# A fused transformer block on one core: last residual through ACT and POOL, sums for both norms on ACT, new order on all engines

## The chip, the cores and the metric

The kernel runs on one core of a Trainium2 chip. The metric is the device time of one execution in microseconds, the median over the runs. The engines are PE (TensorE, matrix products), DVE (VectorE), ACT (ScalarE), POOL (GpSimd) and SP (SyncE, here only a DMA queue).

## The reference

x has 128 sequences of 32 tokens with 128 features; everything is float32. For each sequence a condition vector gives a scale and an offset. With LN(z) = (z - mean) / sqrt(var + 1e-5) over the features:

```
scale, offset = t_emb @ w_scale, t_emb @ w_offset          # one row for each sequence
h = LN(x) * scale + offset
q, k, v = h @ wq / sqrt(128), h @ wk, h @ wv               # 16 heads of 8
q, k = rotary(q), rotary(k)                                # q*cos + swapped(q)*sin
y = softmax(q k^T) v                                       # per sequence and head, 32 x 32
x = x + y @ wo
h2 = gelu((LN(x) * mlp_ln_scale) @ w1) @ w2                # 128 -> 512 -> 128
out = x + h2
```

## The kernel before

The 4096 tokens are 32 tiles of 128 tokens (4 sequences each); a step m is 4 tiles, so there are 8 steps, 0 to 7. A call f(m, lo, hi) works on tiles lo to hi of step m, f(m) on all four; steps 0 and 7 (`SPLIT`) are worked in two halves. Step m uses buffer m mod 2 of hT, qT, kT, k_spread, v_pad, v_diag and gelu.

A step passes through the engines in this order. Statistics of x give mean and variance: in steps 0 and 1 by DVE (`x_statistics`, `x_aggregate`, lines 329 to 339), in steps 2 to 7 by ACT as a sum and a sum of squares (`x_sums`, line 834, whose `Identity` also writes x1_sb, a copy that nobody reads). POOL makes 1/sigma from either (`x_inv_sigma`, `x_inv_sigma_sums`). ACT or POOL normalises (`normalise`, `normalise_pool`), PE transposes (`transpose_norm`, line 1006) into bank_t, DVE multiplies by the scale (`modulate`, 341), POOL or DVE adds the offset into hT (`add_offset`, `add_offset_dve`). PE projects q and k (`project_qk`, 1014) into bank_qk and v (`project_v`, 1026) into bank_o. DVE makes the cosine products and swaps partners (`cosine_products`, `swap_partners`), POOL or DVE finishes the rotation (`rotate`, `rotate_dve`). DMAs spread k (`place_k` on SP, `place_k_act` on ACT's queue, 4 DMAs each) and v (`place_v`) so that heads become blocks of larger products, in k_spread and v_diag, which have to be zeroed once.

Then for each half i (two tiles) of a step: PE's `logits(m, i)` (1033) into two chunks of bank_s, DVE's `shift` (maximum, and subtraction, 383), ACT's `exponentiate` (868), DVE's `transpose_exp` (394), PE's `weigh` (the value product, 1047), DVE's `divide` (399) and `transpose_y` (412). PE's `project_out` (1064) goes to bank_t, DVE adds x (`residual`, 418) into x1_sb. Second norm: DVE's `norm_statistics` and `norm_aggregate` (424, 431), POOL's `mlp_inv_sigma` and `mlp_normalise`, PE's `transpose_mlp_norm` (1071), ACT's `evict_nT`. MLP: PE's `hidden(m, c)` for four chunks into bank_s, ACT's `gelus(m, c)`, PE's `down(m, c)` accumulating in bank_o. Last, DVE's `mlp_residual` (438) adds bank_o into x1_sb, and SP stores (`store`).

bank_s serves logits and hidden, bank_o serves v and the second MLP product, bank_t the transposes and the output projection, so PE waits for semaphores before it writes a bank again. For bank_o after `down` that is `b_res`, which `mlp_residual` raises. ACT's exponential and gelu belong to different tables, and changing between them is an instruction of its own (`ACT_TABLE_LOAD`). `keep_busy(bank, n)` (994) is n products of zeros whose result nobody reads; the kernel before has one.

The order of the work is written out by hand: each of the five blocks is a list of calls with waits between them, and an engine executes its list strictly in order. The lists stand at lines 489 to 651 (DVE), 759 to 820 (POOL), 885 to 987 (ACT), 1096 to 1389 (PE) and 263 to 309 (SP).

Of the kernel before, what the change touches and what calls it, by code (L numbers as in the profile page):

```python
# [40 lines left out]


def build(nc, x, cond, w_scale, w_offset, wqk, wv, wo, ln_scale, w1, w2, rope, identity, out):
    ctx = ExitStack()
    with ctx:
# [266 lines left out]
        def _(dve):  # L312
# [143 lines left out]

            def mlp_normalise_dve(m, lo=0, hi=ST):
                dve.wait_ge(b_rstd, done(m, hi))
                after(dve, b_n, done(m, lo))
                after(dve, b_nT_ps, done(m - 1, hi))  # L460
# [974 lines left out]
```

## Time and profile before

| | before |
|---|---|
| median of 3 runs | 158.97 us (157.89 to 159.01) |
| the profiled execution | 160.32 us |
| its span, first to last instruction | 158.5 us |
| mean granted TensorE clock | 0.955 |
| busy: PE, DVE, POOL, ACT | 135.4, 131.8, 96.4, 88.3 us |
| ACT table loads | 16 of 1.28 us |
| last PE instruction ends, then one addition and the store | 155.7 us |

The profile is of one execution, so a sum over its instructions is a share of 160.32 us (158.5 of span and 1.8 around it), not of the median. Busy time is a union of overlapping instructions. PE's records are two for each float32 product. The granted clock of a stretch is that of TensorE as a share of 2.4 GHz; 0.50 is 1.2 GHz. Names of tiles in rows leave out buffer numbers, and some names are shared: x_sb stands for x1_sb too, w_sb for w2_sb, xn for xn2, mv for the second norm's.

### The profile page before, as it was taken

To read this page: it belongs to the slowest core of one execution; us is meant where nothing else is said; L and a number is where in the kernel's file an instruction comes from. 1 tells how busy PE (TensorE), PEld (TensorE's weight loads), DVE (VectorE), ACT (ScalarE), POOL (GpSimd) and SP (SyncE) were. 2 spreads that over 40 slices of the span, in tenths; PEclk is the share of its full clock that TensorE was granted. 3 is DMA by queue.
4 is the path that set the end of the run, shared out by engine and by line. 5 is a ranking of instruction groups with operands and counts; after the bars stand their busy time and mean duration, and the time that the engine had idled before them with its cause. 6 is when DMAs were issued, how large, how long until landed. Compare 5 with 4: busy or idle time off the path is not lost.

```text
span 158.5 us, 5598 instructions
## 1 busy us (share of the span) xinstructions
PE 135.4 (85%) x2110; PEld 97.8 (62%) x2110; DVE 131.8 (83%) x273; ACT 88.3 (56%) x213; POOL 96.4 (61%) x169
## 2 busy tenths in 40 slices
...
DMA packets 17786, 10.13 MB, mean 64 GB/s; under 512 B 2528, under 2 KB 16864, under 8 KB 17760
## 3 DMA queue, kind: packets, MB, share of 16 engines
...
q14 instruction: 9, 0.07, 0.2%
...
## 4 chain that ended last, share of the span: by engine, by line
PE 59%; DVE 14%; issue 7%; ACT 5%; ACTq 3%; DVEq 0%
PE bank_o L1090 16%; PE bank_s L1080 14%; PE bank_s L1042 7%; PE bank_qk L1060 6%; PE bank_qk L1019 6%; PE bank_t L1067 4%; DVE eT L397 3%; ACTq L854 3%; DVE neg_max L387 2%; PE bank_o L1029 2%; PE bank_t L1074 2%; ACT expd L871 2%; ACT xn L830 2%; DVE swap_qk L370 2%; DVE shifted L390 2%
## 5 line engine op out<-in xcount | busy, mean ns | idle before, releaser
L1090 PE MATMUL bank_o<-w_sb,gelu 128*128 128x128 f32 x256 | 33.2, 278 | 0.0
L1080 PE MATMUL bank_s<-nT,w1s_sb 128*128 128x512 f32 (+1 forms) x80 | 32.2, 518 | 0.8 <-ACT nT L876 0.8
L1090 PEld LDWEIGHTS bank_o<-w_sb,gelu 128*128 128x128 f32 x256 | 30.9, 192 | 2.5 <-issue 1.6
L882 ACT ACTIVATE gelu<-bank_s 128x512 f32<-128x512 f32 (+1 forms) x40 | 19.6, 511 | 12.6 <-PE bank_s L1080 7.5
L871 ACT ACTIVATE expd<-shifted 128x1024 f32<-128x1024 f32 x16 | 16.7, 1055 | 15.1 <-DVE shifted L390 9.8
L725 POOL TENSOR_TENSOR sin_qk<-swap_qk,rope_sb 128x512 f32<-128x512 f32 (+1 forms) x14 | 16.8, 1200 | 8.9 <-issue 8.9
L397 DVE STREAM_TRANSPOSE eT<-expd 128x1024 f32<-128x1024 f32 x16 | 19.6, 1232 | 3.0 <-ACT expd L871 2.8
L390 DVE TENSOR_TENSOR shifted<-bank_s,neg_max 128x1024 f32<-128x1024 f32 x16 | 19.6, 1225 | 1.5
L387 DVE TENSOR_REDUCE neg_max<-bank_s 128x32 f32<-128x1024 f32 x16 | 19.3, 1206 | 1.3 <-PE bank_s L1042 1.1
L1042 PE MATMUL bank_s<-k_spread,qT 64*32 64x256 f32 x512 | 19.0, 413 | 1.2 <-DMA k_spread<-kT 1.2
L743 POOL TENSOR_SCALAR negm<-mv 128x4 f32<-128x4 f32 (+1 forms) x10 | 1.9, 193 | 29.1 <-DVE mv L435 29.0
L1019 PE MATMUL bank_qk<-hT,wqk_sb 128*128 128x512 f32 (+1 forms) x40 | 17.8, 585 | 1.6 <-DVE y_sb L407 1.6
L1080 PEld LDWEIGHTS bank_s<-nT,w1s_sb 128*128 128x128 f32 x80 | 13.7, 194 | 8.3 <-issue 7.9
L1060 PEld LDWEIGHTS bank_qk<-v_diag,eT 128*32 128x32 f32 x1024 | 11.6, 114 | 11.7 <-issue 9.2
L1060 PE MATMUL bank_qk<-v_diag,eT 128*32 128x36 f32 x1024 | 13.6, 205 | 4.5 <-DVE cos_qk L378 2.0
L876 ACT ACTIVATE nT<-bank_t 128x512 f32<-128x512 f32 (+1 forms) x10 | 5.1, 508 | 17.6 <-issue 8.8
L755 POOL TENSOR_SCALAR xn<-x_sb,negm,rstd 128x128 f32<-128x128 f32 x30 | 14.2, 485 | 0.8
L1042 PEld LDWEIGHTS bank_s<-k_spread,qT 64*32 64x32 f32 x512 | 8.6, 112 | 7.5 <-issue 4.1
L1019 PEld LDWEIGHTS bank_qk<-hT,wqk_sb 128*128 128x128 f32 x40 | 8.6, 232 | 7.1 <-issue 6.1
L441 DVE TENSOR_TENSOR x_sb<-bank_o,x_sb 128x512 f32<-128x512 f32 (+1 forms) x10 | 5.7, 570 | 7.9 <-PE bank_o L1090 7.8
L864 ACT ACTIVATE v_pad<-bank_o 128x512 f32<-128x512 f32 (+1 forms) x10 | 5.1, 507 | 12.5 <-issue 11.6
L1067 PE MATMUL bank_t<-wo_sb,yT 128*128 128x128 f32 x64 | 9.5, 288 | 2.8 <-ACT nT L876 1.5
...
## 6 DMA issues: line engine op xcount, KB each, us to landing
...
```

Of the source, the lines that this page charges most:

```text
L387: nc.vector.tensor_reduce(top, src, axis=AX_X, op=ALU.max, negate=True).then_inc(s_max[i], 1)
L390: nc.vector.tensor_tensor(shifted[i][:, :].rearrange("p (r n k) -> p r n k", r=K_GROUPS, k=SEQ), src, top.unsqueeze(3).to_broadcast([P, K_ ...
L397: nc.vector.transpose(eT[i][:, :], expd[i][:, :]).then_inc(s_eT[i], 1)
L725: nc.gpsimd.tensor_tensor(sin_qk[at].rearrange("p (b l) -> p b l", l=SEQ), swap_qk[at].rearrange("p (b l) -> p b l", l=SEQ), rope_sb[:, 1, ...
L871: nc.scalar.activation(expd[i][:, :], shifted[i][:, :], ACT.Exp).then_inc(s_exp[i], 1)
L882: nc.scalar.activation(gelu[m % 2][:, c, cols(lo, hi)], bank_s[:, c, cols(lo, hi)], ACT.Gelu_apprx_tanh).then_inc(b_g, hi - lo)
L1019: last = nc.tensor.matmul(bank_qk[:, at:at + n], wqk_sb[:, P * j:P * (j + 1)], hT[m % 2][:, cols(lo, hi)], start=True, stop=True)
L1042: last = nc.tensor.matmul(bank_s[SEQ * b:SEQ * (b + 1), K_GROUPS * i + r, K_SLOTS * SEQ * t:K_SLOTS * SEQ * (t + 1)], qT[u][rows, c:c + SE ...
L1060: last = nc.tensor.matmul(dst, eT[i][:, at:at + SEQ], v_diag[u][:, 2 * i + t, :, SLOTS * j + g, :], start=True, stop=True)
L1067: last = nc.tensor.matmul(bank_t[:, DIM * t:DIM * (t + 1)], yT[:, P * t:P * (t + 1)], wo_sb[:, :], start=True, stop=True)
L1080: nc.tensor.matmul(bank_s[:, c, cols(lo, hi)], w1s_sb[:, P * c:P * (c + 1)], nT[:, cols(lo, hi)], start=True, stop=True).then_inc(b_h, hi ...
L1090: last = nc.tensor.matmul(bank_o[:, DIM * t:DIM * (t + 1)], gelu[m % 2][:, c, P * t:P * (t + 1)], w2_sb[:, c, :], start=(c == 0 and t == l ...
```

## The change

- Both sums of the second norm in steps 1 to 6 are made by ACT (`x1_sums`: a square and an identity for each tile, each with an accumulated sum) in place of DVE's `norm_statistics` and `norm_aggregate`; POOL makes 1/sigma of them in `mlp_inv_sigma_sums`. x's own sums in step 1 go to ACT too (`XA` now begins at 1). The sums' scaling by 1/128 moves into ACT's instruction, which saves POOL an instruction and a wait in each.
- The last residual of steps 1 to 6 is split: ACT copies bank_o into `mlp_out` (`take_mlp_out`), POOL adds it into x1_sb (`mlp_residual_pool`). PE's waits for bank_o are then for the copy (`s_taken`) in place of the sum (`b_res`).
- v_diag[0] is zeroed by ACT (`zero_v_act`), k_spread[1]'s second half by DVE instead of POOL. w1 is scaled by ACT.
- Tiles are normalised elsewhere: of step 0 by POOL (first half) and DVE (second), of step 3 by POOL, of step 7's first half by DVE, of its second norm's first half by POOL. The last eviction of nT is DVE's.
- `keep_busy` stands in ten places of PE's list with 20 products in all, in place of one.
- All five lists are in a new order; ACT's has two table switches more, its list has 4 placements of k in place of 6, SP's list 16 in place of 14, and the stores of steps 1 to 6 stand behind the last `place_v`.

The diff, with the functions and the lists up to the first value product of step 2 (DVE's a little further):

```diff
 SPLIT = (0, 7)
-XA = (2, 3, 4, 5, 6, 7)
...
+RESULTS_OUT = (1, 2, 3, 4, 5, 6)
+XA = (1, 2, 3, 4, 5, 6, 7)
+XB = (1, 2, 3, 4, 5, 6)
...
+def sums_done(m, hi=ST):
+    return ST * sum(n in XB for n in range(m)) + (hi if m in XB else 0)
+def aggregated(m, hi=ST):
+    return ST * sum(n not in XB for n in range(m)) + (hi if m >= 0 and m not in XB else 0)
+def mean_of_residual(m, t):
+    if m in XB:
+        return mean_1[:, ST * m + t:ST * m + t + 1]
+    return mv[:, t, 0:1]
+def mlp_taken(m, hi=ST):
+    return ST * sum(n in RESULTS_OUT for n in range(m)) + (hi if m in RESULTS_OUT else 0)
...
 place_v(2)
 place_v(3)
+place_k(3, 0)
+place_k(3, 1)
+place_k(4, 1)
+store(0, 0, 2)
+store(0, 2, 4)
 place_v(4)
-place_k(4, 0)
-store(0, 0, 2)
-place_k(4, 1)
+place_v(5)
 place_k(5, 1)
 place_k(5, 0)
-place_v(5)
 place_k(6, 0)
-store(0, 2, 4)
+place_k(6, 1)
 place_v(6)
+place_k(7, 0, 0, 2)
 place_k(7, 1, 0, 2)
-place_k(7, 0, 0, 2)
 place_k(7, 1, 2, 4)
 place_k(7, 0, 2, 4)
 place_v(7, 0, 2)
-store(1)
 place_v(7, 2, 4)
-for m in range(2, 7):
+for m in range(1, 7):
     store(m)
 store(7, 0, 2)
 store(7, 2, 4)
...
                             x1_sb[:, k, :], ALU.add).then_inc(b_res, hi - lo)
+def normalise_dve(m, lo=0, hi=ST):
+    dve.wait_ge(s_rstd, done(m, hi))
+    after(dve, s_xn, done(m, lo))
+    after(dve, s_xnT, done(m - 1, hi))
+    for t in range(lo, hi):
+        n = ST * m + t
+        last = nc.vector.tensor_scalar(xn[:, t, :], x_sb[:, n, :], negm_x[:, n:n + 1],
+                                       rstd_x[:, n:n + 1], ALU.add, ALU.mult)
+    last.then_inc(s_xn, hi - lo)
+def evict_nT_dve(m, lo=0, hi=ST):
+    dve.wait_ge(b_nT_ps, done(m, hi))
+    after(dve, b_nT, done(m, lo))
+    after(dve, b_h, chunks_done(m - 1, hi))
+    nc.vector.tensor_copy(nT[:, cols(lo, hi)], bank_t[:, cols(lo, hi)]).then_inc(b_nT, hi - lo)
...
 set_constants()
 set_warm()
+zero_k_dve(1, 1)
+x_statistics(0, 0, 2)
+x_aggregate(0, 0, 2)
+x_statistics(0, 2, 4)
 zero_k_dve(0, 0)
-x_statistics(0, 0, 2)
-x_statistics(0, 2, 4)
-x_aggregate(0, 0, 2)
 x_aggregate(0, 2, 4)
-x_statistics(1)
-x_aggregate(1)
 copy_modulation()
 modulate(0, 0, 2)
 dve.wait_ge(s_mod, 2)
 add_offset_dve(0, 0, 2)
+normalise_dve(0, 2, 4)
+swap_partners(0, 0)
 modulate(0, 2, 4)
 add_offset_dve(0, 2, 4)
 cosine_products(0, 0)
-swap_partners(0, 0)
 rotate_dve(0, 1, 0, 2)
+swap_partners(0, 1)
+modulate(1)
+cosine_products(0, 1)
+add_offset_dve(1)
+rotate_dve(0, 1, 2, 4)
 rotate_dve(0, 0, 0, 2)
-swap_partners(0, 1)
-cosine_products(0, 1)
-modulate(1)
-add_offset_dve(1)
-rotate_dve(0, 0, 2, 4)
-rotate_dve(0, 1, 2, 4)
 modulate(2)
+swap_partners(1, 0)
+cosine_products(1, 0)
 shift(0, 0)
-cosine_products(1, 0)
-swap_partners(1, 0)
 swap_partners(1, 1)
+cosine_products(1, 1)
 transpose_exp(0, 0)
-cosine_products(1, 1)
 shift(0, 1)
 divide(0, 0)
 modulate(3)
 transpose_exp(0, 1)
 residual(0, 0, 2)
 norm_statistics(0, 0, 2)
-shift(1, 1)
+norm_aggregate(0, 0, 2)
 divide(0, 1)
-norm_aggregate(0, 0, 2)
-transpose_y(0, 2, 4)
 shift(1, 0)
-transpose_exp(1, 1)
 cosine_products(2, 0)
 swap_partners(2, 0)
+shift(1, 1)
+transpose_y(0, 2, 4)
 cosine_products(2, 1)
 swap_partners(2, 1)
+transpose_exp(1, 1)
 transpose_exp(1, 0)
 residual(0, 2, 4)
 divide(1, 1)
 divide(1, 0)
 norm_statistics(0, 2, 4)
+modulate(4)
 norm_aggregate(0, 2, 4)
 transpose_y(1)
-modulate(4)
+swap_partners(3, 0)
 cosine_products(3, 0)
-swap_partners(3, 0)
+swap_partners(3, 1)
 cosine_products(3, 1)
+shift(2, 1)
 residual(1)
-swap_partners(3, 1)
-shift(2, 1)
-modulate(5)
-norm_statistics(1)
 shift(2, 0)
 mlp_residual(0, 0, 2)
 transpose_exp(2, 1)
 transpose_exp(2, 0)
-norm_aggregate(1)
+modulate(5)
+divide(2, 1)
+divide(2, 0)
+shift(3, 0)
+swap_partners(4, 0)
+cosine_products(4, 0)
 shift(3, 1)
-divide(2, 0)
-divide(2, 1)
-shift(3, 0)
+cosine_products(4, 1)
 transpose_y(2)
-transpose_exp(3, 1)
-cosine_products(4, 0)
-swap_partners(4, 0)
+mlp_residual(0, 2, 4)
 swap_partners(4, 1)
 transpose_exp(3, 0)
-cosine_products(4, 1)
 residual(2)
-mlp_residual(0, 2, 4)
+transpose_exp(3, 1)
+modulate(6)
...
         offT[:, first:first + batches].unsqueeze(2).to_broadcast([P, batches, SEQ]),
         ALU.add).then_inc(s_hT, hi - lo)
+def mlp_inv_sigma_sums(m, lo=0, hi=ST):
+    k = tiles(m, lo, hi)
+    n = sums_done(m, hi)
+    pool.wait_ge(b_sums, 2 * n)
+    after(pool, b_n, done(m - 1, hi))
+    nc.gpsimd.tensor_tensor(msq_1[:, lo:hi], mean_1[:, k], mean_1[:, k], ALU.mult).then_inc(b_moments, hi - lo)
+    nc.gpsimd.tensor_scalar(sqeps_1[:, lo:hi], sumsq_1[:, k], 1.0 / DIM, EPS, ALU.mult,
+                            ALU.add).then_inc(b_moments, hi - lo)
+    pool.wait_ge(b_moments, 2 * n)
+    nc.gpsimd.tensor_tensor(veps[:, lo:hi], sqeps_1[:, lo:hi], msq_1[:, lo:hi],
+                            ALU.subtract).then_inc(b_veps, hi - lo)
+    pool.wait_ge(b_veps, done(m, hi))
+    nc.gpsimd.tensor_tensor(rstd[:, lo:hi], veps[:, lo:hi], half_neg[:, lo:hi],
+                            ALU.pow).then_inc(b_rstd, hi - lo)
+def mlp_residual_pool(m, lo=0, hi=ST):
+    k = tiles(m, lo, hi)
+    pool.wait_ge(s_taken, mlp_taken(m, hi))
+    nc.gpsimd.tensor_tensor(x1_sb[:, k, :], mlp_out[:, cols(lo, hi)].rearrange("p (t d) -> p t d", d=DIM),
+                            x1_sb[:, k, :], ALU.add).then_inc(b_res, hi - lo)
...
 for t in range(lo, hi):
-    last = nc.gpsimd.tensor_scalar(xn2[:, t, :], x1_sb[:, ST * m + t, :], negm[:, t:t + 1],
-                                   rstd[:, t:t + 1], ALU.add, ALU.mult)
+    last = nc.gpsimd.tensor_scalar(xn2[:, t, :], x1_sb[:, ST * m + t, :], mean_of_residual(m, t),
+                                   rstd[:, t:t + 1], ALU.subtract, ALU.mult)
 last.then_inc(b_n, hi - lo)
...
-zero_v(0)
-zero_k_pool(1, 1)
+zero_k_pool(0, 1)
+zero_k_pool(1, 0)
 x_inv_sigma(0, 0, 2)
+normalise_pool(0, 0, 2)
 x_inv_sigma(0, 2, 4)
-x_inv_sigma(1)
-zero_k_pool(0, 1)
+x_inv_sigma_sums(1)
 x_inv_sigma_sums(2)
 normalise_pool(2)
 zero_v(1)
+rotate(0, 0, 2, 4)
 x_inv_sigma_sums(3)
-zero_k_pool(1, 0)
 rotate(1, 1)
+normalise_pool(3)
 pool.wait_ge(s_mod, 2)
 add_offset(2)
-scale_w1()
 rotate(1, 0)
 add_offset(3)
-x_inv_sigma_sums(4)
 mlp_inv_sigma(0, 0, 2)
 mlp_normalise(0, 0, 2)
+x_inv_sigma_sums(4)
+rotate(2, 1)
 x_inv_sigma_sums(5)
-rotate(2, 1)
 rotate(2, 0)
 mlp_inv_sigma(0, 2, 4)
+mlp_normalise(0, 2, 4)
+rotate(3, 1)
+x_inv_sigma_sums(6)
 add_offset(4)
-rotate(3, 1)
-mlp_normalise(0, 2, 4)
 rotate(3, 0)
-x_inv_sigma_sums(6)
-mlp_inv_sigma(1)
+normalise_pool(6)
+mlp_inv_sigma_sums(1)
 mlp_normalise(1)
...
-                             accum_out=sum_x[:, t:t + 1]).then_inc(s_sums[m], 1)
+        nc.scalar.activation(x1_sb[:, t, :], x_sb[:, t, :], ACT.Identity, scale=-1.0 / DIM,
+                             accum_out=negm_x[:, t:t + 1]).then_inc(s_sums[m], 1)
+def x1_sums(m, lo=0, hi=ST):
+    act.wait_ge(s_x1, done(m, hi))
+    if m in XA:
+        act.wait_ge(s_sums[m], 2 * hi)
+    for t in range(ST * m + lo, ST * m + hi):
+        nc.scalar.activation(square_x[:, t, :], x1_sb[:, t, :], ACT.Square,
+                             accum_out=sumsq_1[:, t:t + 1]).then_inc(b_sums, 1)
+        nc.scalar.activation(x_sb[:, t, :], x1_sb[:, t, :], ACT.Identity, scale=1.0 / DIM,
+                             accum_out=mean_1[:, t:t + 1]).then_inc(b_sums, 1)
+def take_mlp_out(m, lo=0, hi=ST):
+    act.wait_ge(b_o, done(m, hi))
+    after(act, b_res, done(m - 1, hi))
+    nc.scalar.activation(mlp_out[:, cols(lo, hi)], bank_o[:, cols(lo, hi)], ACT.Copy).then_inc(s_taken, hi - lo)
+def zero_v_act(u):
+    nc.scalar.activation(v_diag[u][:, :, :, :, :].rearrange("p t b h c -> p (t b h c)"),
+                         zero_sb[:, 0:1].to_broadcast([P, ST * TILE_BATCHES * V_BLOCK]),
+                         ACT.Copy).then_inc(s_vzero[u], 1)
+def scale_w1_act():
+    act.wait_ge(s_mlp_w, 3 * LANDED)
+    nc.scalar.activation(w1s_sb[:, :], w1_sb[:, :], ACT.Copy, scale=lns_sb[:, 0:1]).then_inc(s_w1s, 1)
...
-act.wait_ge(s_const, 2)
+act.wait_ge(s_const, 3)
+zero_v_act(0)
 load_table(ACT.Exp, 0)
-normalise(0, 0, 2)
-normalise(0, 2, 4)
-load_table(ACT.Exp, 1)
+x_sums(1)
 x_sums(2)
+evict_v(0, 0, 2)
 normalise(1)
-place_k_act(0, 0, 0, 2)
-evict_v(0, 0, 2)
+place_k_act(0, 1, 0, 2)
+evict_v(0, 2, 4)
 x_sums(3)
 place_k_act(0, 1, 2, 4)
-evict_v(0, 2, 4)
-normalise(3)
 exponentiate(0, 0)
+x_sums(7, 0, 2)
+evict_v(1)
 place_k_act(1, 1)
 exponentiate(0, 1)
+x_sums(5)
 x_sums(4)
-evict_v(1)
-exponentiate(1, 1)
-x_sums(5)
-x_sums(6)
+scale_w1_act()
+x_sums(7, 2, 4)
 evict_nT(0, 0, 2)
 exponentiate(1, 0)
+evict_v(2)
+exponentiate(1, 1)
+gelus(0, 0, 0, 2)
+gelus(0, 1, 0, 2)
+gelus(0, 2, 0, 2)
 normalise(4)
-evict_v(2)
-place_k_act(2, 0)
-x_sums(7, 0, 2)
-gelus(0, 0, 0, 2)
+evict_v(3)
+load_table(ACT.Gelu_apprx_tanh, 1)
+gelus(0, 3, 0, 2)
+x_sums(6)
+evict_nT(0, 2, 4)
+gelus(0, 0, 2, 4)
+gelus(0, 1, 2, 4)
 normalise(5)
-evict_v(3)
-gelus(0, 1, 0, 2)
-place_k_act(3, 1)
-gelus(0, 2, 0, 2)
-gelus(0, 3, 0, 2)
 exponentiate(2, 1)
-evict_nT(0, 2, 4)
 exponentiate(2, 0)
-gelus(0, 0, 2, 4)
+x1_sums(1)
+gelus(0, 2, 2, 4)
...
+keep_busy(bank_s[:, 3, :], 5)
 modulation()
 transpose_norm(0, 0, 2)
+keep_busy(bank_s[:, 3, :], 2)
+pe.wait_ge(s_mod, 2)
+pe.wait_ge(s_attn_w, 3 * LANDED)
+project_qk(0, 0, 2)
 pe.wait_ge(s_hs, done(0, 2))
 transpose_norm(0, 2, 4)
 pe.wait_ge(s_mod, 2)
-pe.wait_ge(s_attn_w, 3 * LANDED)
-project_qk(0, 0, 2)
+project_v(0, 0, 2)
+keep_busy(bank_s[:, 3, :], 2)
 project_qk(0, 2, 4)
 pe.wait_ge(s_hs, done(0))
 transpose_norm(1)
-pe.wait_ge(s_mod, 2)
-project_v(0, 0, 2)
+keep_busy(bank_s[:, 3, :], 1)
+pe.wait_ge(s_vp, done(0, 2))
+project_v(0, 2, 4)
+keep_busy(bank_s[:, 3, :], 1)
 pe.wait_ge(s_hs, done(1))
 transpose_norm(2)
-pe.wait_ge(s_vp, done(0, 2))
-project_v(0, 2, 4)
-logits(0, 0)
 pe.wait_ge(s_swap, done(0))
 pe.wait_ge(s_cos, done(0))
 project_qk(1)
+logits(0, 0)
+keep_busy(bank_s[:, 3, :], 1)
+pe.wait_ge(s_vp, done(0))
+project_v(1)
+keep_busy(bank_s[:, 3, :], 2)
 logits(0, 1)
 pe.wait_ge(s_hs, done(2))
-transpose_norm(3)
+keep_busy(bank_t, 4)
 pe.wait_ge(s_swap, done(1))
 pe.wait_ge(s_cos, done(1))
 weigh(0, 0)
-pe.wait_ge(s_vp, done(0))
-project_v(1)
+transpose_norm(3)
+pe.wait_ge(s_vp, done(1))
+project_v(2)
 pe.wait_ge(s_wo_w, LANDED)
 pe.wait_ge(s_hs, done(3))
 project_out(0, 0, 2)
-pe.wait_ge(s_shift[1], 1)
-logits(1, 1)
 weigh(0, 1)
 pe.wait_ge(s_shift[0], 1)
 logits(1, 0)
 pe.wait_ge(s_y[0], 1)
 pe.wait_ge(s_y[1], 1)
 project_qk(2)
+pe.wait_ge(s_shift[1], 1)
+logits(1, 1)
 pe.wait_ge(s_x1, done(0, 2))
 transpose_mlp_norm(0, 0, 2)
-pe.wait_ge(s_vp, done(1))
-project_v(2)
+pe.wait_ge(s_w1s, 1)
+pe.wait_ge(s_shift[0], 2)
+hidden(0, 0, 0, 2)
+hidden(0, 1, 0, 2)
+pe.wait_ge(s_vp, done(2))
+keep_busy(bank_o, 1)
+project_v(3)
+pe.wait_ge(s_shift[1], 2)
+hidden(0, 2, 0, 2)
+hidden(0, 3, 0, 2)
+pe.wait_ge(s_swap, done(2))
+pe.wait_ge(s_cos, done(2))
+keep_busy(bank_qk, 1)
 pe.wait_ge(b_nT, done(0, 2))
 project_out(0, 2, 4)
-pe.wait_ge(s_swap, done(2, 2))
-pe.wait_ge(s_cos, done(2, 2))
 weigh(1, 1)
-pe.wait_ge(s_swap, done(2))
-pe.wait_ge(s_cos, done(2))
 weigh(1, 0)
 pe.wait_ge(s_x1, done(0))
 transpose_norm(4)
-pe.wait_ge(s_w1s, 1)
-pe.wait_ge(s_shift[0], 2)
-hidden(0, 0, 0, 2)
+pe.wait_ge(s_vp, done(3))
+down(0, 0, 0, 2)
 pe.wait_ge(s_y[0], 2)
 pe.wait_ge(s_y[1], 2)
 project_qk(3)
+pe.wait_ge(b_g, CHUNKS * done(0, 0) + 8)
+logits(2, 1)
 pe.wait_ge(s_hs, done(4))
+transpose_mlp_norm(0, 2, 4)
+down(0, 1, 0, 2)
+hidden(0, 0, 2, 4)
+hidden(0, 1, 2, 4)
+pe.wait_ge(b_nT, done(0))
 project_out(1)
-pe.wait_ge(s_shift[1], 2)
-logits(2, 1)
-pe.wait_ge(s_vp, done(2))
-project_v(3)
-hidden(0, 1, 0, 2)
+pe.wait_ge(b_g, CHUNKS * done(0, 2) + 4)
+logits(2, 0)
+down(0, 2, 0, 2)
+down(0, 3, 0, 2)
 pe.wait_ge(s_x1, done(1))
 transpose_norm(5)
-pe.wait_ge(s_vp, done(3))
-down(0, 0, 0, 2)
-pe.wait_ge(b_g, CHUNKS * done(0, 0) + 4)
-logits(2, 0)
 pe.wait_ge(s_shift[1], 3)
-hidden(0, 2, 0, 2)
-hidden(0, 3, 0, 2)
-pe.wait_ge(s_hs, done(5))
-transpose_mlp_norm(0, 2, 4)
-down(0, 1, 0, 2)
-down(0, 2, 0, 2)
-down(0, 3, 0, 2)
-pe.wait_ge(b_g, CHUNKS * done(0, 0) + 8)
-logits(3, 1)
-pe.wait_ge(s_shift[0], 3)
-hidden(0, 0, 2, 4)
+hidden(0, 2, 2, 4)
 pe.wait_ge(b_res, done(0, 2))
 project_v(4)
-hidden(0, 1, 2, 4)
+pe.wait_ge(s_swap, done(3, 2))
+pe.wait_ge(s_cos, done(3, 2))
+weigh(2, 1)
 pe.wait_ge(s_swap, done(3))
 pe.wait_ge(s_cos, done(3))
 weigh(2, 0)
-pe.wait_ge(s_vp, done(4))
-down(0, 0, 2, 4)
-pe.wait_ge(b_g, CHUNKS * done(0, 2) + 4)
+pe.wait_ge(s_shift[0], 3)
 logits(3, 0)
-weigh(2, 1)
-pe.wait_ge(s_shift[1], 4)
-hidden(0, 2, 2, 4)
 hidden(0, 3, 2, 4)
...
```

## Rows read from the trace of the kernel before

**Rows 1.** The page's first part: busy us (share of the span) and instructions per engine.
```profile
PE 135.4 (85%) x2110; PEld 97.8 (62%) x2110; DVE 131.8 (83%) x273; ACT 88.3 (56%) x213; POOL 96.4 (61%) x169
```

**Rows 2.** Table by stretches: us, busy us of each engine, PEclk, DMA share, GB/s.
```profile
30.00:35.00 5.00, 3.66 (x69) 2.08 (x72) 3.71 (x8) 3.88 (x18) 2.71 (x5) 0.50 0.07 18
70.00:80.00 10.00, 10.00 (x172) 6.72 (x171) 9.66 (x26) 7.87 (x19) 7.63 (x11) 1.00 0.11 31
```

**Rows 3.** The chain that ended last, at full clock: start us, us, what.
```profile
62.90 0.76 PE bank_qk L1060 x52
...
72.77 0.71 PE bank_qk L1060 x59
...
77.63 0.44 PE bank_t L1011 x4
...
78.07 1.72 PE bank_qk L1019 x4
...
80.68 0.89 PE bank_t L1067 x8
...
81.57 1.79 PE bank_o L1090 x16
...
83.80 1.02 PE bank_s L1042 x32
...
153.91 1.80 PE bank_o L1090 x16
```

**Rows 4.** The same chain, in the stretches of low clock.
```profile
31.50 1.19 PE bank_t L1067 x4
...
32.69 1.97 PE bank_s L1042 x32
...
45.98 1.19 PE bank_qk L1060 x64
```

**Rows 5.** Timeline of DVE: start us, us, engine line op out<-in xcount [idle before].
```profile
1.68 1.76 DVE L321 MEMSET k_spread<- 128x2048 f32 x1 [0.38 <-issue]
...
56.17 0.86 DVE L428 BATCH_NORM_STATS2 stats<-x_sb 128x6 f32<-128x128 f32 x4
...
60.19 2.46 DVE L397 STREAM_TRANSPOSE eT<-expd 128x1024 f32<-128x1024 f32 x2 [0.37 <-ACT expd L871]
...
62.57 0.34 DVE L435 BATCH_NORM_AGGREGATE mv<-stats 128x2 f32<-128x6 f32 x4
...
87.95 0.69 DVE L441 TENSOR_TENSOR x_sb<-bank_o,x_sb 128x512 f32<-128x512 f32 x1
...
116.03 0.41 DVE L474 TENSOR_TENSOR sin_qk<-swap_qk,rope_sb 128x256 f32<-128x256 f32 x1
...
144.71 0.60 DVE L462 TENSOR_SCALAR xn<-x_sb,negm,rstd 128x128 f32<-128x128 f32 x2
```

**Rows 6.** Waits up to 62 us: who for whom: us in total, times, longest.
```profile
DVE eT L397 <- ACT expd L871: 1.7, 3, 0.9
```

**Rows 7.** Timeline of ACT and its DMA queue, 40 to 52 us.
```profile
40.57 0.29 ACT L837 ACTIVATE square_x<-x_sb 128x128 f32<-128x128 f32 x1
...
41.16 0.29 ACT L837 ACTIVATE square_x<-x_sb 128x128 f32<-128x128 f32 x1
...
46.23 2.44 ACTq L854 DMA_DIRECT2D k_spread<-kT  x4
...
50.02 1.28 ACT L882 ACT_TABLE_LOAD   x1
...
51.32 0.38 ACT L882 ACTIVATE gelu<-bank_s 128x256 f32<-128x256 f32 x1
```

**Rows 8.** Groups by line and shape: busy us, mean ns of one, idle before.
```profile
L871 ACT ACTIVATE expd<-shifted 128x1024 f32<-128x1024 f32 x16 | 16.7, 1055 | 15.1 <-DVE shifted L390 9.8 <-issue 5.3
...
L882 ACT ACTIVATE gelu<-bank_s 128x512 f32<-128x512 f32 x24 | 13.7, 597 | 7.0 <-issue 4.4 <-PE bank_s L1080 2.5
...
L737 POOL TENSOR_TENSOR kT<-cos_qk,sin_qk 128x512 f32<-128x512 f32 x6 | 7.6, 1271 | 1.0 <-POOL sin_qk L725 0.8 <-DVE cos_qk L378 0.2
```

More of the change, by code:

```diff
@@ L318, in set_constants @@
                 nc.vector.memset(half_neg[:, :], -0.5).then_inc(s_const, 1)
+                nc.vector.memset(zero_sb[:, :], 0.0).then_inc(s_const, 1)
             def zero_k_dve(u, g):
@@ L425, in norm_statistics @@
                 dve.wait_ge(s_x1, done(m, hi))
-                after(dve, b_mv, done(m - 1, hi))
+                after(dve, b_mv, aggregated(m - 1, hi))
                 for t in range(lo, hi):
@@ L455, in add_offset_dve @@
                     ALU.add).then_inc(s_hT, hi - lo)
[L457 to L460, printed above, removed]
-                for t in range(lo, hi):
-                    last = nc.vector.tensor_scalar(xn2[:, t, :], x1_sb[:, ST * m + t, :], negm[:, t:t + 1],
-                                                   rstd[:, t:t + 1], ALU.add, ALU.mult)
-                last.then_inc(b_n, hi - lo)
             def rotate_dve(m, j, lo=0, hi=ST):
@@ L874, in evict_nT @@
                 act.wait_ge(b_nT_ps, done(m, hi))
+                after(act, b_nT, done(m, lo))
                 after(act, b_h, chunks_done(m - 1, hi))
@@ L1217, in _ @@
             weigh(3, 0)
-            pe.wait_ge(b_res, done(0))
-            project_v(5)
-            pe.wait_ge(s_x1, done(2))
-            transpose_norm(6)
+            weigh(3, 1)
+            pe.wait_ge(b_g, CHUNKS * done(0) + ST * 2)
+            logits(4, 0)
+            pe.wait_ge(b_g, CHUNKS * done(0) + ST * 3)
+            logits(4, 1)
             pe.wait_ge(s_y[0], 4)
```

392 lines of the change are left out of this document (197 added, 195 removed).

## The prediction

> **What bounds the kernel now.** I read the page's busy shares first. PE, the tensor engine, leads with 135.4 us, DVE, the vector engine, has 131.8, POOL 96.4 and ACT 88.3 [rows 1]. The table by stretches of time then shows two different kernels in one span: from 30 to 35 us PE is busy 3.66 of 5 us at the lower of its two clock levels (granted 0.50, 1.2 GHz), from 70 to 80 us it is busy all of 10 us at the full 2.4 GHz [rows 2]. The chain of waits says the same: from 62.90 us, where the first value product of step 2 starts, nearly every link is PE, to 155.71 us [rows 3].
>
> So I keep accounts by PE. Its work at full clock is a sum of pieces [rows 3]: a transpose of a step 0.44, the q/k projection 1.72 (a step's four hidden chunks, as wide, 3.44), v or output projection 0.89, a pair of tiles' logits 1.02 and value product 0.71, the second MLP product 3.58 (1.79 for two chunks). A step is 0.44 x 2 + 1.72 + 0.89 x 2 + 2.04 + 1.42 + 3.44 + 3.58 = 14.9, eight steps 118.9. The program's lateness is the time minus the work done by then. At 62.90 the pieces ahead in PE's list add to 30.8 (4 q/k, 5 v and 2 output projections, 6 transposes, 7 logits, 4 value products, 6 half chunks of hidden, 4 of the second product, a half transpose, the modulation's 0.3), so it is 32.1 late; at 155.71 it is 155.7 - 118.9 = 36.8 late. What comes before 62.90 costs 32 us, what comes behind only 4.7. Relieving DVE helps only where PE waits for it, mostly in the first third.
>
> **The change, part by part.** Each item is summed against the profiled execution (160.32 us, span 158.5); its difference is then taken off the median 158.97.
>
> (a) DVE's list up to the exp transposes of step 2, which end at 62.65 [rows 5]. Out go statistics and aggregate of x for step 1 (like 0.86 and 0.34 [rows 5], 1.2 together), one sine rotation of step 0 (two instructions of 0.41, some 0.9 with the gap), and, moved behind this point, the modulate of step 5 (as wide as the 0.69 of the addition) and the statistics of step 1 (0.86): 3.65. In comes the normalisation of two tiles, 0.60. In comes also a memset of 1.76, but between the two halves' statistics in the first 7 us, when DVE only waits for POOL, ACT and PE to bring the first half back; I cost it at nothing, and at 1.76 if that cover is gone. Work on the path: 3.65 - 0.60 = 3.05 less. Walking the new lists of all engines from these durations, the transposes end at 59.0, 3.6 earlier: 0.6 comes from waits, of which DVE has 1.7 for the exponential alone [rows 6]. Bounds: 3.05 - 1.76 = 1.3 and, with the slow clock below gone, 5.2.
>
> (b) The clock. 19 more dummy matmuls of 256 columns are put into PE's gaps (20 of 0.43 at full clock, 8.6 us, against one), nearly all before 50 us. On the chain, 4 products took 1.19 instead of 0.44, 32 logits 1.97 instead of 1.02, 64 value products 1.19 instead of 0.71 [rows 3, 4]: 2.2 us. Part of it is in (a) already, so I add nothing; ends 0 and 2.2. Where they stand behind a wait they can delay the next real piece; four of them ahead of the first value product would take 1.7, or 3.4 at 1.2 GHz, in a gap that is 2.6 in my walk.
>
> (c) The first value product of step 2 is now that of the half transposed first: one exp transpose, 2.46 / 2 = 1.2 earlier [rows 5].
>
> (d) By then PE's new list has done one piece of logits less (1.02) and one half chunk of hidden more (0.43): 0.6 lost.
>
> (e) From there on DVE loses, for steps 2 to 6, statistics and aggregates (5 x 1.2), the aggregate of step 1, six residuals of 0.69 (4.1) and, net of what it takes on, smaller items of some 1: over 11 us. PE is full there, so that is slack, not time: only the 4.7 us of lateness gained behind 62.90 can shrink. My walk has PE waiting once, about 1.5 us, for the y transpose of step 2, which stands behind both shifts of step 3, and no more for DVE after it; I take 3.9 instead of 4.7, 0.8 gained (ends -1 and 3).
>
> (f) ACT. The two sums of a tile take 0.59 (start to start of the squares [rows 7]), a step 2.35. It gains 7 steps of that (16.5), six copies like the 0.60 of gelu [rows 8] (3.6), the zeros (2304 columns, by 1024 in 1.06 [rows 8] about 2.4, before its first tile can be normalised), w1's scaling (0.6) and two table switches (2.6); it loses 10 tiles of normalising and two placements in its queue, 2.44 each by the one shown [rows 7]. A middle step holds exp 2.1, gelu 2.4, two evictions 1.2, sums 2.35, copy 0.6 and 2 to 3 table loads of 1.28: 11.2 to 12.5 against PE's 14.9. I cost it at nothing; the cover is some 2.4 us per step.
> A gelu starts at 51.32, 0.02 us after the table load of 50.02 has ended [rows 7]: a switch costs 1.28 here. The Trainium skill (ScalarE: Activation LUTs, "What ACT_TABLE_LOAD costs") sets about 1.38 us of draining beside those 1.28, which would speak against this change's two more switches; by it the 18 loads would cost ACT 25 us more, and a middle step would fill up to PE's 14.9, so that the third rival below would be the likeliest. The trace does not bear it out.
>
> (g) POOL takes six additions of 1.27 [rows 8] (7.6), two offsets, eight normalised tiles and two half rotations net, and gives up two memsets and a scaling: about 107 us in all. PE no longer waits for the addition, only for ACT's copy, before the next product or v projection may write the bank; queued behind each addition on POOL are a rotation or the next normalisation, due several us later in my walk. Nothing. SP gets two placements more (2.44 each) and the stores of steps 1 to 6 behind everything; SP waits anyway and the last store stays the last. Nothing, 1 at worst.
>
> Sum: 3.6 + 1.2 - 0.6 + 0.8 = 5.0. A walk on paper leaves out the small handoffs between engines; I take 1.0 off. **4.0 us less**: span 154.5, time 158.97 - 4.0 = 155.0.
>
> **Rivals.**
> First, the walk holds in full and the clock stays up: 5.0 plus part of (b), 5 to 6.5 less, 152.5 to 154. For it: PE's own work, 118.9, leaves room, and DVE falls to about 119. Against: the walk has no handoffs in it, and DVE alone has some 1.7 us of waits for the exponential before 62 us [rows 6].
> Second, no gain beyond 1%: the clock still falls in the gaps, the fillers delay real pieces by about a us, the memset counts (1.3 instead of 3.6), the 1.5 us wait of (e) is doubled. 1.3 + 1.2 - 0.6 - 1.5 + about 0.5 is 0.9: 158.1. For it: from 70 us PE is full [rows 2], so most of DVE's relief is worth nothing.
> Third, slower: the sums of the residual, 2.35 us in one block, stand ahead of an exponential, gelu or copy that DVE or PE waits for. Steps 1 to 6 have one such block each, and ACT does it the moment the residual is ready. If each block pushes what stands behind it past its due time by 1 us, 6 us are lost and the 4.0 becomes 2.0 slower: 161. It decides from 4.0 / 6 = 0.7 us a block. For it: copy and sums come between exponentials; a table load may stand in front. Against: 2.4 us of spare time a step, and an exponential that DVE waits for only 1.7 us up to 62 us now [rows 6], with as many sums on ACT there.
>
> **How the numbers follow.** Forecast 155.0, alone 154 to 157: 0.54. First rival 0.22, second 0.14, third 0.10. A measurement of this kernel tells about 1%, 1.6 us, from no change. Range 152.8 to 158.2: it takes in the first rival but its end and the second nearly whole, and leaves out the slower one. Faster by over 1%: 0.54 + 0.22 = 0.76; within 1%: 0.14; slower: 0.10.
>
> **What would show it.** Right: the first value product of step 2 starts at 58 to 59.5 us instead of 62.9; PE's logits and q/k projections of steps 0 and 1 last 1.02 and 1.72, not double; PE idles less than 1 us in any 10 behind 80 us; DVE's busy time is near 119 with its gaps now in the second half; ACT's near 109. Wrong: (a) falls if that value product still starts behind 61; (b) if pieces at 1.2 GHz remain on the chain; (e) if PE waits for DVE or ACT repeatedly behind 75 us; (f) if an exponential or gelu starts late right behind a block of sums, with PE idle at that time; (g) if PE waits for the copy.

## The result, and the profile after

The changed kernel takes 157.04 us (median of 4 runs, 156.88 to 157.16), the kernel before 158.99 (157.89 to 159.09): ratio 0.989, 95% interval 0.985 to 0.994. The gain is 1.95 us where 4.0 were forecast. The profiled execution lies on its median (157.05 us, span 155.2), while that of before lay 1.3 above its own (160.32). Executions that fell in a second, slower state of the chip are left out of the times and ratios below.

Page of the changed kernel, busy us and instructions (before: [rows 1]):

```profile
PE 138.7 (89%) x2148; PEld 101.3 (65%) x2148; DVE 121.2 (78%) x210; ACT 109.0 (70%) x327; POOL 117.3 (76%) x182
```

DVE gives up 10.6 us and ACT takes 20.7, as forecast (109). POOL takes 20.9, where the prediction's 107 stood for 11. Timeline of PE in the changed kernel (start us, us, what, idle before and its releaser): the first value product of step 2, and behind it every wait of over 0.3 us:

```profile
56.46 0.78 PE L1139 MATMUL bank_qk<-v_diag,eT 128*32 128x36 f32 x64 [0.28 <-DVE eT L427]
...
103.28 0.63 PE L1153 MATMUL bank_t<-ident,xn 128*128 128x128 f32 x4 [1.26 <-POOL xn L787]
...
115.96 0.71 PE L1108 MATMUL bank_o<-wv_sb,hT 128*128 128x128 f32 x4 [0.34 <-ACT mlp_out L898]
...
119.79 0.63 PE L1153 MATMUL bank_t<-ident,xn 128*128 128x128 f32 x4 [1.40 <-POOL xn L787]
```

Kept by the prediction's account (time minus PE's work done at full clock), the changed kernel is 26.3 us late at 56.46, against 32.1 at 62.90 before: 5.8 won. It is 28.6 late at 100.6 and 33.5 at the end of PE's list (152.4), against 36.8 before. So the lead has grown to over 6 us by 100 us, and some 3 are lost again between 100 and 125. The table by stretches has them as PE's idle time, 1.26 and 1.74 us (us, then busy us of PE, PEld, DVE, ACT, POOL, the granted clock, DMA share, GB/s):

```profile
100.00:110.00 10.00, 8.74 (x218) 6.13 (x216) 6.89 (x15) 4.74 (x10) 7.10 (x8) 1.00 0.20 51
110.00:120.00 10.00, 8.26 (x146) 6.16 (x139) 9.50 (x9) 8.95 (x25) 9.12 (x14) 1.00 0.10 26
```

POOL's timeline from 111 us to the wait at 119.79 shows no idle time of weight, but one item of 3.13 us:

```profile
111.72 1.28 POOL L748 TENSOR_TENSOR x_sb<-mlp_out,x_sb 128x512 f32<-128x512 f32 x1
112.96 0.73 POOL L759 TENSOR_TENSOR sin_qk<-swap_qk,rope_sb 128x256 f32<-128x256 f32 x1
113.85 0.72 POOL L771 TENSOR_TENSOR kT<-cos_qk,sin_qk 128x256 f32<-128x256 f32 x1 [0.17 <-POOL sin_qk L759]
...
115.39 1.03 POOL L742 TENSOR_TENSOR rstd<-veps,half_neg 128x4 f32<-128x4 f32 x1
116.52 3.13 POOL L787 TENSOR_SCALAR xn<-x_sb,mean,rstd 128x128 f32<-128x128 f32 x4
```

That is the second norm's normalisation. Groups of the changed kernel (line, operation, count, busy us, mean ns), the two norms beside each other:

```profile
L787 POOL TENSOR_SCALAR xn<-x_sb,mean,rstd 128x128 f32<-128x128 f32 x24 | 18.8, 796 | 0.6
L683 POOL TENSOR_SCALAR xn<-x_sb,negm_x,rstd_x 128x128 f32<-128x128 f32 x16 | 7.7, 499 | 0.4 <-PE bank_t L1090 0.4
L787 POOL TENSOR_SCALAR xn<-x_sb,mv,rstd 128x128 f32<-128x128 f32 x8 | 6.3, 798 | 0.3
```

and the second norm's in the kernel before:

```profile
L755 POOL TENSOR_SCALAR xn<-x_sb,negm,rstd 128x128 f32<-128x128 f32 x30 | 14.2, 485 | 0.8
```

Same shape, same type, same engine. Before, the mean is negated once and the tile is made with ALU.add and ALU.mult, 0.49 us; now it is ALU.subtract and ALU.mult, 0.80 us. Over 32 tiles that is 10 us of POOL, as much as lies between 107 and 117.

### The profile page after: what moved, and what is told of

Same layout as the page of the kernel before. It is cut to its first block and busy times, and to the rows that moved or that the text cites. A ratio compares the mean times of both kernels' runs of the same rounds, so it can differ in the third digit from the quotient of the medians.

```text
span 155.2 us, 5747 instructions
## 1 busy us (share of the span) xinstructions
PE 138.7 (89%) x2148; PEld 101.3 (65%) x2148; DVE 121.2 (78%) x210; ACT 109.0 (70%) x327; POOL 117.3 (76%) x182
## 5 line engine op out<-in xcount | busy, mean ns | idle before, releaser
L759 POOL TENSOR_TENSOR sin_qk<-swap_qk,rope_sb 128x512 f32<-128x512 f32 (+1 forms) x16 | 18.2, 1139 | 4.0 <-issue 3.0
L787 POOL TENSOR_SCALAR xn<-x_sb,mean,rstd 128x128 f32<-128x128 f32 x24 | 18.8, 796 | 0.6
L1121 PE MATMUL bank_s<-k_spread,qT 64*32 64x256 f32 x512 | 16.8, 381 | 0.6 <-DMA k_spread<-kT 0.6
L1098 PE MATMUL bank_qk<-hT,wqk_sb 128*128 128x512 f32 (+1 forms) x40 | 15.7, 518 | 0.9 <-DVE hT L497 0.7
L408 DVE TENSOR_TENSOR cos_qk<-bank_qk,rope_sb 128x512 f32<-128x512 f32 x16 | 10.8, 676 | 2.2 <-POOL qT L771 2.0
L890 ACT ACTIVATE square_x<-x_sb 128x128 f32<-128x128 f32 x24 | 7.2, 299 | 7.6 <-DVE x_sb L450 7.6
L400 DVE STREAM_SHUFFLE swap_qk<-bank_qk 128x512 f32<-128x512 f32 x16 | 11.7, 735 | 0.0
L1108 PEld LDWEIGHTS bank_o<-wv_sb,hT 128*128 128x128 f32 x64 | 8.2, 191 | 3.9 <-DVE x_sb L471 1.5
L1146 PEld LDWEIGHTS bank_t<-wo_sb,yT 128*128 128x128 f32 x64 | 8.5, 191 | 3.5 <-issue 3.4
L1098 PEld LDWEIGHTS bank_qk<-hT,wqk_sb 128*128 128x128 f32 x40 | 7.0, 190 | 5.8 <-issue 4.8
```

The lines of the kernel that those rows point to most:

```text
L759: nc.gpsimd.tensor_tensor(sin_qk[at].rearrange("p (b l) -> p b l", l=SEQ), swap_qk[at].rearrange("p (b l) -> p b l", l=SEQ), rope_sb[:, 1, ...
L787: last = nc.gpsimd.tensor_scalar(xn2[:, t, :], x1_sb[:, ST * m + t, :], mean_of_residual(m, t), rstd[:, t:t + 1], ALU.subtract, ALU.mult)
L1098: last = nc.tensor.matmul(bank_qk[:, at:at + n], wqk_sb[:, P * j:P * (j + 1)], hT[m % 2][:, cols(lo, hi)], start=True, stop=True)
L1121: last = nc.tensor.matmul(bank_s[SEQ * b:SEQ * (b + 1), K_GROUPS * i + r, K_SLOTS * SEQ * t:K_SLOTS * SEQ * (t + 1)], qT[u][rows, c:c + SE ...
```

## The experiments

**The adding form back (e1_add, e9_add_again).** Everything else stays:

```diff
-    nc.scalar.activation(x_sb[:, t, :], x1_sb[:, t, :], ACT.Identity, scale=1.0 / DIM,
+    nc.scalar.activation(x_sb[:, t, :], x1_sb[:, t, :], ACT.Identity, scale=-1.0 / DIM,
                          accum_out=mean_1[:, t:t + 1])
...   # mlp_inv_sigma, for steps 0 and 7: negm = -mean, as before
-                                   rstd[:, t:t + 1], ALU.subtract, ALU.mult)
+                                   rstd[:, t:t + 1], ALU.add, ALU.mult)
```

> The changed kernel with POOL's second normalisation written as addition of the negated mean and multiplication again, in place of subtraction and multiplication (ACT's sums are scaled by -1/128; in steps 0 and 7 the negation on POOL comes back, 0.2 us each). Theory P (the subtracting form costs POOL 0.80 us a tile against 0.45, 1.3 us a step, and makes PE wait twice between 100 and 120 us): a tile takes 0.45 to 0.49, POOL's busy time falls from 117 by 10 us, PE's waits of 1.3 and 1.4 us for the normalised tiles go, and the time falls by 2 to 3 us, to 154.0 to 155.0. Rival Q (the tile is slow because POOL and another engine get in each other's way, whatever the operation): a tile still takes 0.8 us and the time stays at 157.0. Rival R (POOL is late, but something else is right behind it, the residual's path or k's rotation of step 7): tiles 0.45, time within 0.7 of 157.0.

Measured: 153.11 us (ratio to before 0.962, 0.956 to 0.967). Again on another chip:

> The changed kernel with the adding form on POOL once more, as the base of the two kernels with extra vector work and to see how firm its lead is. Theory: 152.7 to 153.4 us, 3.5 to 4.3 less than the changed kernel's 157.0. Rival (part of the earlier 153.1 was luck of the executions): 154.5 or more.

Measured: 153.34 us (0.962, 0.956 to 0.968). Of the first of the two, the group; of the second, the same stretches and the first value product of step 2:

```profile
L789 POOL TENSOR_SCALAR xn<-x_sb,mean,rstd 128x128 f32<-128x128 f32 x24 | 10.4, 448 | 0.6
```

```profile
100.00:110.00 10.00, 10.00 (x231) 7.78 (x231) 8.86 (x17) 6.41 (x24) 6.51 (x8) 1.00 0.20 48
110.00:120.00 10.00, 10.00 (x210) 7.66 (x209) 9.37 (x12) 9.91 (x16) 6.26 (x12) 1.00 0.11 27
...
56.19 0.76 PE L1141 MATMUL bank_qk<-v_diag,eT 128*32 128x36 f32 x64 [0.20 <-DVE eT L428]
```

POOL is busy 107.2 and 107.6 us, the 107 of the prediction. The waits are gone, the lead at 56 us is about the same, and from there to the end (148.7) PE loses 3.8 us where the subtracting form loses 7.2. One word in POOL's instruction costs 3.7 to 3.9 us. The changed kernel itself ran on another chip, but its ratio to the kernel before on that chip (0.985 to 0.994) lies clear of both (0.956 to 0.968). This is the fastest version found, faster than both kernels.

**The subtracting form in the kernel before (e2_before_sub).** The 30 tiles on POOL and two on DVE take `ALU.subtract` of the mean; the negation goes.

> The kernel before with the subtracting form alone (the mean as it comes from DVE's aggregate, no negation on POOL; also in DVE's two tiles). Theory P: 30 tiles on POOL go from 0.45 to 0.80, POOL busy 96.4 + 10 - 2 = about 105; since POOL waits 29 us for the second norm's statistics there, the time moves by under 1 us, 159.0 to 160.0. Rival Q: the tiles stay at 0.45 to 0.5.

Measured: 165.78 us, ratio 1.035 (1.026 to 1.044); 819 ns a tile on POOL. DVE's two tiles take 344 ns each in either form, so it is POOL that is slow at this, not the form everywhere. My expectation of under 1 us missed. POOL has 59 idle us in it, so throughput was not the matter; it stands in the way from `residual` to `transpose_mlp_norm`. PE's waits name it, 5.6 us in all; two of the seven:

```profile
112.79 0.63 PE L1073 MATMUL bank_t<-ident,xn 128*128 128x128 f32 x4 [1.13 <-POOL xn L754]
...
123.27 0.63 PE L1073 MATMUL bank_t<-ident,xn 128*128 128x128 f32 x4 [0.83 <-POOL xn L754]
```

The first value product of step 2 is only 0.3 later (63.18), the last one of the program 5.5 (147.92 for 142.38).

**No fillers (e3_nofill), and narrow ones (e5_narrow).** e3 drops all `keep_busy` calls of the changed kernel, e5 keeps them with 32 columns each:

```diff
-    nc.tensor.matmul(bank[:, 0:256], warm[:, 0:DIM], warm[:, DIM:DIM + 256], start=True, stop=True)
+    nc.tensor.matmul(bank[:, 0:32], warm[:, 0:DIM], warm[:, DIM:DIM + 32], start=True, stop=True)
```

> The changed kernel without any of its 20 products of zeros. Theory C (they keep the clock up, which is worth the 2 us or more that the slow clock cost on the chain of the kernel before, and stand only in gaps): the granted clock falls below 1.00 in several stretches before 50 us, and the time rises by 1.5 to 3 us, to 158.5 to 160. Rival (the pieces at low clock are hidden by DVE, which is busy 9.6 of 10 us from 20 to 50 us): within 0.7 us of 157.0.

> The changed kernel with its 20 products of zeros in their places but 32 columns wide in place of 256, so that PE executes as many instructions in the same order while the fillers take an eighth of the time. Theory C (without the fillers the clock falls, and that costs the time): clock below 1.00 in several stretches, time near that of the kernel without fillers, 163 to 168. Rival S (the stalls of up to 2.4 us inside value products and logits that appeared without fillers hang on where instructions stand in PE's stream, not on the clock): no such stalls, 157 to 160.

Measured: e3 166.91 us (1.047, 1.040 to 1.055), e5 159.83 (1.004, 1.000 to 1.008), the changed kernel 157.04. e3 missed what I expected by 7 us. Its timeline of PE shows where, beside what the clock takes:

```profile
46.86 0.27 PE L1139 MATMUL bank_qk<-v_diag,eT 128*32 128x36 f32 x7 [1.13 <-issue]
...
64.10 0.26 PE L1139 MATMUL bank_qk<-v_diag,eT 128*32 128x36 f32 x4 [1.62 <-issue]
...
81.69 2.88 PE L1121 MATMUL bank_s<-k_spread,qT 64*32 64x256 f32 x64 [2.36 <-issue]
```

A group of like products stops in its middle (the third of the rows: ahead of a group) and waits for nothing that the profile knows; with a fourth stop of 0.69 at 98.86 these are 5.8 us, and behind each of the second and third PE runs at a lower granted clock (0.66 from 65 to 70 us, 0.76 from 80 to 85). The stops come 247 or 248 of PE's records apart (two records for each product). Neither the changed kernel nor e5 has them, though e5's fillers do almost no work. So 7 of the 10 us between e3 and the changed kernel go away with 20 short products in the list, and 3 need their width. For the latter the first q/k products show the clock (x4 counts records); e3, then e5, then the changed kernel:

```profile
8.97 2.05 PE L1098 MATMUL bank_qk<-hT,wqk_sb 128*128 128x256 f32 x4 [1.27 <-DVE hT L497]
...
18.55 3.17 PE L1098 MATMUL bank_qk<-hT,wqk_sb 128*128 128x512 f32 x4
```

```profile
8.99 2.05 PE L1098 MATMUL bank_qk<-hT,wqk_sb 128*128 128x256 f32 x4 [0.58 <-DVE hT L497]
...
18.35 1.88 PE L1098 MATMUL bank_qk<-hT,wqk_sb 128*128 128x512 f32 x4
```

```profile
8.76 1.10 PE L1098 MATMUL bank_qk<-hT,wqk_sb 128*128 128x256 f32 x4 [0.44 <-DVE hT L497]
...
16.66 1.88 PE L1098 MATMUL bank_qk<-hT,wqk_sb 128*128 128x512 f32 x4
```

What the stops are is not shown: the changed kernel runs through the same counts of products without one.

How much of the lead is clock shows in e5's first value product of step 2:

```profile
59.16 0.76 PE L1139 MATMUL bank_qk<-v_diag,eT 128*32 128x36 f32 x64 [0.29 <-DVE eT L427]
```

It comes 2.7 us behind the changed kernel's 56.46, and the only difference is the fillers' width.

**Fillers in the kernel before (e4_before_fill).** 22 of them in its gaps up to 46 us.

> The kernel before with 22 products of zeros in the gaps of its own PE list up to 46 us. Theory C: clock near 1.00 throughout, the first value product of step 2 starts 1 to 2.5 us earlier than at 62.9, and the time falls by 1 to 2.5 us, to 156.5 to 158. Rival (DVE's list sets the pace of the first 60 us whatever the clock): within 0.7 us of 159.0.

Measured: 160.07 us (1.006, 1.001 to 1.011), no gain; the profiled execution is at a granted clock of 1.00 instead of 0.955. The first value product of step 2 starts at 62.12 instead of 62.90:

```profile
62.12 0.77 PE L1060 MATMUL bank_qk<-v_diag,eT 128*32 128x36 f32 x64 [0.34 <-DVE eT L397]
```

The old order gets 0.8 us out of the fillers there: the item that it waits for is DVE's. But this kernel has stops too, which the kernel before does not have there, so 0.8 is not the price of the clock alone:

```profile
35.21 0.40 PE L1042 MATMUL bank_s<-k_spread,qT 64*32 64x256 f32 x1 [0.57 <-issue]
...
45.54 0.51 PE L1060 MATMUL bank_qk<-v_diag,eT 128*32 128x36 f32 x34 [0.78 <-issue]
```

At 44.27 DVE's list is 1.7 us ahead of the kernel before. The division that waits for the product with the second stop comes only 1.3 ahead, and another 0.5 goes in a longer wait for the exponential of step 2 (0.87 for 0.37). So 22 products more bring stops here, where 20 fewer bring them in the new order: what counts is where the products stand, and by which rule is open.

**Extra work on DVE (e11_pad_early, e12_pad_late).** Both are the adding form with 14 statistics of a constant tile, whose result nobody reads:

```diff
+def spare_statistics(lo, hi):
+    for k in range(lo, hi):
+        nc.vector.bn_stats(spare[:, k, :], warm[:, 0:DIM])
...   # early: behind rotate_dve(0, 1, 2, 4), divide(0, 0), cosine_products(3, 1)
...   # late: behind transpose_y(3), transpose_y(4), transpose_y(5)
```

> The adding form with 14 statistics of a constant tile (0.21 to 0.24 us each, 3.1 us in all) put back into DVE's list where the change took such work out, ahead of the exponential's transposes of step 2. Theory (DVE's list paces the program up to the first value product of step 2): that product starts 2.7 to 3.2 us later than the adding form's 55.7, and the time is 2 to 3.2 us longer. Rival (the fillers and PE's new order made the lead, and DVE has slack): it starts less than 1 us later, and the time is less than 1 us longer.

> The same 14 statistics, 3.1 us, but in the stretch where the prediction called DVE's relief slack: 5 behind the transpose of y of step 3, 5 of step 4, 4 of step 5. Theory (PE is full there, what DVE gives up is slack): less than 0.8 us longer than the adding form. Rival (one stage's late vector work delays PE although DVE is busy only 8 us of 10): 1.5 to 3 us longer.

Measured beside e9's 153.34: early 154.88, 1.5 longer; late 155.14, 1.8 longer. In e11 and in e12:

```profile
57.68 0.76 PE L1149 MATMUL bank_qk<-v_diag,eT 128*32 128x36 f32 x64 [0.20 <-DVE eT L429]
```

```profile
77.16 1.10 PE L1169 MATMUL bank_s<-nT,w1s_sb 128*128 128x512 f32 x2 [0.84 <-DVE shifted L422]
```

Both missed. Early, the 14 statistics (3.0 us) move the first value product of step 2 by 1.5 (57.68 against 56.19), half of what the theory said. Late, where I had called DVE's time slack, as much work costs as much (the two times overlap: 154.2 to 156.5 and 154.8 to 155.5): a shift comes 0.8 late with the statistics queued ahead of it, and the rest is lost in small waits between 100 and 120 us.

**The change's two moves undone one by one, in the adding form.** e7_dveres puts `mlp_residual` of steps 1 to 6 back into DVE's list (PE's waits are for `b_res` again), e8_dvestats the second norm's statistics (`XB = ()`).

> The adding form with the last residual of steps 1 to 6 back on DVE (no copy on ACT, no addition on POOL). Theory F (the move of the residual brings little, since DVE has room behind 80 us): time within 1 of 153.1, DVE busy 4 us more. Rival G (DVE is what PE waits for, or PE waits longer for bank_o): 154.5 or more.

> The adding form with the second norm's statistics of steps 1 to 6 back on DVE, right behind each residual (no sums on ACT). Theory H (DVE paces the program up to some 80 us, and 1.2 us a step count there fully): 155 to 157. Rival I (PE is full from 60 us, so DVE's 7 us more are hidden): within 1 of 153.1.

Measured: e7 160.04 us (1.006, 1.002 to 1.010), some 7 longer than the adding form's 153.1 and 153.3 on two other chips; e8 156.87 (0.989, 0.984 to 0.993), some 3.6 longer. Of e7's executions the profiled one (158.97, clock 1.00) is the shortest, 5.7 above e9's profiled one, and five of the other six have a granted clock of 0.987 to 0.989: so 5 to 6 us are the waits and what follows from them, and the rest goes with the clock. In e7:

```profile
101.21 1.16 PE L1104 MATMUL bank_o<-wv_sb,hT 128*128 128x128 f32 x8 [2.50 <-DVE x_sb L472]
...
118.94 0.71 PE L1104 MATMUL bank_o<-wv_sb,hT 128*128 128x128 f32 x4 [2.03 <-DVE x_sb L472]
```

In e8 DVE gets 7.0 us back, and the value product at 72.73 waits for it:

```profile
72.73 0.78 PE L1147 MATMUL bank_qk<-v_diag,eT 128*32 128x36 f32 x64 [0.91 <-DVE eT L428]
```

The copy of bank_o is worth more than its share of DVE's time: 3.7 us of residuals cost 6 to 7, and 4.5 of that are these two waits. The v projection has to have bank_o, and DVE frees it only when its list gets there. The places where I put the six residuals are mine; better ones may cost less, so this is the price of this order.

**k's placement of step 7 on ACT's queue (e6_actk, e10_actk_again).** e1's profiled execution, 1.8 us above e1's median, has a wait of PE for v_diag behind SP's list:

```profile
PE bank_qk L1141 <- DMA v_diag<-v_pad: 2.1, 1, 2.1
```

So `place_k_act(7, 1, 0, 2)`, ahead of `x1_sums(5)`, replaced `place_k(7, 1, 0, 2)`.

> The kernel with the adding form and one of SP's four placements of k of step 7 moved to ACT, ahead of the sums of step 5, where ACT waits. Theory D (behind POOL the next bound is SP's list: sixteen DMAs of k take 12.1 us there, and the value product of step 7 waits 2.1 us for v_diag): that wait falls below 0.5 us and the time by 1 to 2 us against the adding form's 153.1, to 151.0 to 152.2. Rival E (DVE or ACT is right behind): within 0.5 of 153.1.

> The adding form with one placement of k of step 7 moved from SP's list to ACT's queue, beside the adding form on the same chip. Theory: its profile no longer has the 2.1 us wait of PE for v_diag, so it is 0.5 to 2 us under the adding form. Rival: the wait is in the adding form's profiled execution only (its others were 1.5 to 2.2 us shorter than that one), and ACT's issue time costs as much as is gained: within 0.5 us of it, or up to 2 us slower, as the 154.9 against 153.1 on two chips says.

Measured: 154.91 and 155.11 us, on the same chip 1.8 longer than e9. The wait is not in e9's trace (e11's has it, with 1.5), so it belongs to some executions, and there was little to win in the others. What stands behind the placement on ACT comes later. In e10, ACT's queue and then PE:

```profile
106.40 2.48 ACTq L922 DMA_DIRECT2D k_spread<-kT  x4
```

```profile
114.34 0.71 PE L1110 MATMUL bank_o<-wv_sb,hT 128*128 128x128 f32 x4 [0.47 <-ACT mlp_out L899]
```

This and one of 0.16 are PE's only waits behind 60 us in it. They make up most of the 0.9 us between the two profiled executions (154.12 and 153.25); the rest of the 1.8 between the medians has no trace.

## Why the prediction was off

The direction was right and the size was not: 157.04 for 155.0. Against the profiled execution of before the sum was 4.0 and the measured difference 3.3; the steps miss by more than that, in both directions.

- (a), (b), (c), (d), the lead at the first value product of step 2: forecast 3.6 + 1.2 - 0.6 = 4.2 at 58 to 59.5 us, measured 5.8 at 56.46. The exp transposes of step 2 end at 57.2 instead of 59.0, so (a) is 5.4, just over its upper bound of 5.2, and (c) is 1.0. I gave the clock nothing above (a), in (b). In e5, where the fillers are narrow, the transposes end at 59.9: 2.7 of the 5.4 are the clock, more than (b)'s upper end of 2.2, and DVE's shorter list with the new order is the other 2.7, less than 3.6. By e11, DVE work ahead of this point is worth about half its length; by that (a)'s 3.05 would be some 1.5, an estimate, for e11's work stands in other places. How the remainder divides among the reordered lists was not separated. That (a) came out too small in one part and too large in the other, with a net of +1.6, is luck.
- (e) forecast a loss of 3.9 us behind that point. The adding form loses 3.8, the kernel as changed 7.2. The walk was right for what it contained. Its premise, that DVE's time behind 62 us is slack because PE is full there [rows 2], does not hold in the new order: put back, 2.9 us of work cost 1.8 (e12), and the statistics and the residuals cost 3.6 and some 7 (e8, e7). Whether it was slack in the old order was not tested.
- (f) right. ACT is busy 109.0 us, as forecast, and the sums' blocks hardly make PE wait: one copy stands behind a block, a table load and an exponential, and PE gets it 0.34 us late at 115.96. A gelu starts at 59.37 where its table load has ended at 59.36, as in [rows 7]:

```profile
58.08 1.28 ACT L950 ACT_TABLE_LOAD   x1
59.37 0.38 ACT L950 ACTIVATE gelu<-bank_s 128x256 f32<-128x256 f32 x1
```

- (g) **is the step that failed**: POOL at 107 us, cost nothing. The list of its items was complete (the adding form has 107.2), but the change of `ALU.add` to `ALU.subtract` in `mlp_normalise` was taken as the same instruction. It should have been an unknown with bounds, for the trace of before has no such form. It made POOL 117 us and cost 3.7 to 3.9 us, against 1.95 gained in all. The two waits for the normalised tiles, 1.26 and 1.40, stood in no term. The one wait of 0.34 us for the copy is of no weight. The Trainium skill (GPSIMD Engine Reference, "3.1 Elementwise — side-by-side cycle accounting") prices an elementwise instruction of POOL by its elements, about 1.8 cycles each at best and 2.6 with two inputs. The rows differ by 348 ns (796 against 448) at the same number of elements, so that is not enough here.
- The 1.0 for handoffs wasn't needed: the adding form loses what the walk says.
- The step from profiled execution to median: I took a difference that had been summed against 160.32 off 158.97. 1.3 of the missing 2.05 us is this: the changed kernel's four executions lie within 0.3 us, at granted clocks of 0.998 to 1.00, and what the change takes away was larger in the execution that I summed than in the median one. The clock is a likely reason (over all the experiments, executions of before at 0.978 took 158.0 to 159.0 us, those at 0.957 159.7 to 160.4), but at 0.965 to 0.968 they spread from 157.9 to 160.4, and no run tests it.

The balance: +1.6 in the lead, -3.3 behind it, +1.0 of handoffs, together -0.7, and -1.3 for the median. So a miss of 2 us is the sum of larger ones, and it would have been 4.6 without the surplus in the lead and the handoffs. The first rival, the walk in full at 152.5 to 154, is what the adding form shows (153.1 and 153.3); one instruction kept the changed kernel from it. Of "PE idles less than 1 us in any 10 behind 80 us", two stretches were the refutation, and they pointed at the cause. The third rival (ACT's blocks) is refuted by the timeline.
